# A decoder layer on one core: four buffers for rounded weight pieces, two turns moved to the second block, and scores ahead of the transposes of the rounded x

### What is the reference?

```python
x = layernorm(x + attn(x))            # 16 heads of 32; softmax(q1 k1) - lam * softmax(q2 k2), times v, times o_w
x = layernorm(x + xattn(x, ctx, seg)) # 375 context rows; latent keys (128) + rope (64); window k in [seg - 8, seg]
x = layernorm(x + ffn(x))             # gate, up, down with F = 1408

# ffn: weights and activations are rounded to fp8 values with one scale per row
w_scale = max(abs(W[:, idx]), axis=1) / 448;  qw = fp8(W / w_scale)
t = silu(g) * u;                              y = qlinear(t, w_down)
```

### Which lines change?

`Pieces` gets four buffers. The two new ones lie in the storage of `gate_s`, which holds the gate's scales in the second block, so `gate_s` is allocated on all 128 partitions and its first 112 rows are used as before. Pieces 32 and 33 are turned by SyncE in the second block, behind the loads of the scales, which wait for the turns of pieces 30 and 31 out of the storage that they fill. TensorE's wait ahead of the first product with `down_w` covers the last four pieces. In the fused turns the scores of the next batch are issued ahead of the transposes of the rounded x.

```diff
-        self.qt = [sb(f"qt{k}", [P, D], BF16) for k in range(2)]
+        self.qt = [sb(f"qt{k}", [P, D], BF16) for k in range(2)] + spare
-        self.turn_out = [sem(f"turn_out{k}") for k in range(2)]
+        self.turn_out = [sem(f"turn_out{k}") for k in range(4)]
...
-        magic_sub(dve, self.qt[p % 2][:, 0:width], y, bits).then_inc(self.quant, 1)
+        magic_sub(dve, self.qt[p % 4][:, 0:width], y, bits).then_inc(self.quant, 1)
...
-        return 16 * sum(self.tiles(q) for q in range(p % 2, p + 1, 2))
+        return 16 * sum(self.tiles(q) for q in range(p % 4, p + 1, 4))
...
-            sp.dma_start(dst, self.qt[p % 2][:, h * P:(h + 1) * P], transpose=True).then_inc(self.turn_out[p % 2], 16)
+            sp.dma_start(dst, self.qt[p % 4][:, h * P:(h + 1) * P], transpose=True).then_inc(self.turn_out[p % 4], 16)
...
-        gate_s = keep("gate_s", [T, F])
+        gate_sf = keep("gate_s", [P, F])
+        gate_s = gate_sf[0:T]
...
+            spare = [gate_sf[:, k * (D // 2):(k + 1) * (D // 2)].bitcast(BF16) for k in range(2)]
+            pieces = Pieces(sb, sem, chain, ident, identb, per_max, spare)
...
                     turn_piece(s)
-                for p in (STEPS, STEPS + 1):
-                    turn_piece(p)
                 sp.wait_ge(drain_act, drains_until(place["S", ()])[1])
...
-                    if p >= 2:
-                        dve.wait_ge(pieces.turn_out[p % 2], pieces.turned(p - 2))
+                    if p >= 4:
+                        dve.wait_ge(pieces.turn_out[p % 4], pieces.turned(p - 4))
...
                 sp.wait_ge(scales_out, 16)
+                for p in (STEPS - 2, STEPS - 1):
+                    sp.wait_ge(pieces.turn_out[p % 4], pieces.turned(p))
                 for s_, rows in ((gate_s, scales_gu[0]), (up_s, scales_gu[1]), (down_s, scales[2 * FC:2 * FC + DC])):
...
+                for p in (STEPS, STEPS + 1):
+                    pieces.turn(sp, p, gate_w, up_w, down_w)
                 for b in range(B):
...
-                        for p in (STEPS, STEPS + 1):
-                            pe.wait_ge(pieces.turn_out[p % 2], pieces.turned(p))
+                        for p in range(STEPS - 2, STEPS + 2):
+                            pe.wait_ge(pieces.turn_out[p % 4], pieces.turned(p))
...
+                    if b + 1 < B:
+                        scores(b, b + 1, (b - 1, "QR" if b else "QR1"))
                     if b > 0:
                         turn_rounded_x(b)
-                    if b + 1 < B:
-                        scores(b, b + 1, (b - 1, "QR" if b else "QR1"))
```

More of the change, by code:

```diff
@@ L92, with __init__ @@
 class Pieces:
-    def __init__(self, sb, sem, chain, ident, identb, per_max):
+    def __init__(self, sb, sem, chain, ident, identb, per_max, spare):
         self.chain, self.ident, self.identb, self.per_max = chain, ident, identb, per_max
@@ L364, in build @@
             sinv = sb("sinv", [T, HG, 2])
-            pieces = Pieces(sb, sem, chain, ident, identb, per_max)
+            spare = [gate_sf[:, k * (D // 2):(k + 1) * (D // 2)].bitcast(BF16) for k in range(2)]
+            pieces = Pieces(sb, sem, chain, ident, identb, per_max, spare)
             ring = ps("proj_ps", [P, 2, 512])
@@ L1077, in _ @@
                 sp.wait_ge(scales_out, 16)
+                for p in (STEPS - 2, STEPS - 1):
+                    sp.wait_ge(pieces.turn_out[p % 4], pieces.turned(p))
                 for s_, rows in ((gate_s, scales_gu[0]), (up_s, scales_gu[1]), (down_s, scales[2 * FC:2 * FC + DC])):
-                    sp.dma_start(s_[:].rearrange("t (u n) -> t u n", n=P), rows.unsqueeze(0).broadcast_to([T, *rows.shape])).then_inc(scales_in, 16)
+                    sp.dma_start(s_[:, :].rearrange("t (u n) -> t u n", n=P),
+                                 rows.unsqueeze(0).broadcast_to([T, *rows.shape])).then_inc(scales_in, 16)
+                for p in (STEPS, STEPS + 1):
+                    pieces.turn(sp, p, gate_w, up_w, down_w)
                 for b in range(B):
```

### What did one profiled run look like?

One profiled execution on the slowest core, in us unless ns is written; L12 is line 12 of the kernel. 1 busy time (PEld: TensorE's weight loads), 2 busy tenths in 40 slices (PEclk: granted clock), 3 DMA queues, 4 the chain that ended last, 5 costly groups with the idle time before them and its releaser, 6 DMA issues.

```text
span 710.2 us, 11605 instructions
## 1 busy us (share of the span) xinstructions
PE 634.2 (89%) x4489; PEld 463.1 (65%) x4489; DVE 521.1 (73%) x835; ACT 337.7 (48%) x771; POOL 219.8 (31%) x195
## 2 busy tenths in 40 slices
PE   5979998999989997749999999999999999997853
PEld 5769964886778653338868858587585876745331
DVE  1877859989989886542664497896979879777574
ACT  1657646557556665402514317354263743544333
POOL 2134431351063022036071352424534245020110
PEclk9999999999999998959999799999999999998975
DMA  8947491352245623042010100002010010000000
GB/s 298 408 133 204 135 167 49 91 120 78 60 114 113 215 86 102 16 123 58 1 45 1 46 1 23 23 1 60 0 48 11 15 46 1 14 0 14 0 14 26
DMA packets 39919, 52.53 MB, mean 74 GB/s; under 512 B 26010, under 2 KB 30401, under 8 KB 38329
## 3 DMA queue, kind: packets, MB, share of 16 engines
q1 hardware_dynamic: 32377, 34.50, 16.7%
q0 software_dynamic: 7488, 17.29, 9.7%
HBM read 43.25 MB, written 4.16 MB: 67 GB/s over the span
## 4 chain that ended last, share of the span: by engine, by line
PE 39%; DVE 9%; ACT 6%; issue 1%; POOL 0%; DVEq 0%
PE ring L1224 14%; PE ring L1155 6%; PE ring L1242 4%; PE s_ps L1191 3%; PE ring L1161 3%; PE s_ps L1186 3%; PE ring L1143 2%; PE ring L1262 1%; ACT k_r L1343 1%; ACT hq_t L1403 1%; PE ring L1214 1%; DVE w_in L84 1%; DVE hq L89 1%; ACT mask L1368 1%; PE ring L1177 1%
## 5 line engine op out<-in xcount | busy, mean ns | idle before, releaser
L640 PE MATMUL proj_ps<-x_t,w_in 128*128 128x224 f32 x512 | 107.4, 364 | 7.2 <-DMA w_in<-in_w_qk 7.1
L256 POOL DMA_INDIRECT rows_kv<-key_table,row_idx x64 | 64.3, 1004 | 152.6 <-PE ring L1214 94.5
L1224 PE MATMUL ring<-w_in,oc_t 128*112 128x512 f32 x256 | 111.3, 592 | 0.0
L640 PEld LDWEIGHTS proj_ps<-x_t,w_in 128*128 128x128 f32 x512 | 95.9, 193 | 10.9 <-issue 7.0
L837 ACT ACTIVATE prob<-score_ps,smax 112x112 f32<-112x112 f32 x256 | 66.1, 367 | 54.7 <-DVE smax L911 54.7
L1224 PEld LDWEIGHTS ring<-w_in,oc_t 128*112 128x112 f32 x256 | 45.1, 177 | 61.0 <-issue 60.5
L1098 POOL TENSOR_TENSOR w_in<-w_in,up 112x1024 f32<-112x1024 f32 (+1 forms) x14 | 29.0, 2093 | 107.9 <-ACT w_in L1378 107.9
L911 DVE TENSOR_REDUCE smax<-score_ps 112x8 f32<-112x896 f32 x32 | 34.8, 1087 | 17.0 <-PE score_ps L661 16.7
L1475 DVE SCALAR_TENSOR_TENSOR xprob<-outside,s_ps 112x1024 f32<-112x1024 bf16 x8 | 9.8, 1221 | 45.9 <-PE s_ps L1191 45.9
L1382 ACT ACTIVATE up<-w_in,hs 112x1408 f32<-112x1408 f32 x7 | 10.3, 1468 | 69.6 <-DVE hs L1512 69.6
L135 POOL DMA_INDIRECT raw<-in_w_gate,order x11 | 16.3, 1482 | 78.7 <-ACT summ L159 73.0
(11 more groups left out here) (172 smaller groups left out, 1364.8 us busy)
## 6 DMA issues: line engine op xcount, KB each, us to landing
rows_kv<-in_ctx_t SPq DMA_DIRECT2D x8, 750.0 KB, 5.2
w_in<-in_w_o SPq DMA_DIRECT2D x4, 1024.0 KB, 5.1
w_in<-in_w_qk SPq DMA_DIRECT2D x3, 1024.0 KB, 14.5
raw<-in_w_down POOLq DMA_DIRECT2D x4, 704.0 KB, 7.3
key_table<-key_rows POOLq DMA_DIRECT2D x8, 281.2 KB, 7.4
x_t<-in_x_t SPq DMA_DIRECT2D x4, 448.0 KB, 4.8
x_all<-in_x SPq DMA_DIRECT2D x1, 1792.0 KB, 11.7
out<-x_all SPq DMA_DIRECT2D x8, 224.0 KB, 2.2
```

Of the source, the lines that this page charges most:

```text
L256: pool.indirect_dma_start(rows_kv[half][:, t, :], None, table[:], bass.IndirectOffsetOnAxis(row_idx[:, b * NT + t:b * NT + t + 1], 0))\
L640: mm = pe.matmul(r[:, i * 2 * T:(i + 1) * 2 * T], wqk[:, j, 2 * e + i, c, :], x_t[pair % 2][:, c, :], start=(c == 0), stop=(c == DC - 1))
L1224: mm = pe.matmul(r[0:T, :], oc_t[:, h].rearrange("p g q -> p (g q)"), wvo[:, h, :], start=(h == 0), stop=(h == NH - 1))
```

### How long did it take before?

| what | value |
|---|---|
| time, median of 3 runs | 714.87 us (706.05 to 715.79) |
| the profiled execution: its time, and the span in the trace | 712.06 us, 710.2 us |
| TensorE busy, matmuls | 634.2 us, 89% of the span |
| VectorE busy | 521.1 us, 73% |
| ScalarE busy | 337.7 us, 48% |
| GpSimd busy | 219.8 us, 31% |
| mean granted TensorE clock | 0.950 of full speed |
| end of the first block | at 310.8 us |

### What was predicted before the run?

The prediction took TensorE, busy 89% of the span, to bound the kernel. Its terms, 7.3 + 4.4 + 2 + 1 = 14.7 us off 714.87, gave about 700 us, range 692 to 710.

### What happened to the run time?

The kernel now needs 3.4% less time.

The changed kernel takes 686.47 us (median of 4 runs, 684.12 to 687.45) against 712.88 us of the kernel before in the same comparison. The ratio is 0.9663, with a 95% interval from 0.9615 to 0.9712: some 24 us less, where 14.7 us were forecast. The profiled execution took 686.94 us, its span is 685.1 us.

What follows compares the result with a forecast made beforehand.

Steps and rivals of the forecast that it cites:

- Fused turns: Second block's fused turns: scores cover TensorE's 1.8 us wait for the rounded x, less an exposed copy; 1 us net.
- First block: First block: four buffers remove VectorE's two long waits, passed to TensorE as 6.3 us, plus about 1 us of followers.
- End of the first block: First block's end: with the last two turns moved, about 4.4 us of TensorE's 9.2 us idle goes, 4.8 us left.
- Clock behind that end: Second block's start: a shorter idle may spare some low-clock loss in x weights and query matmuls; 2 of about 4 us.
- Exposed copy: Fused turns where no query work follows the transposes: their copy is exposed, counted within the 1 us net.
- The way to a slower time: Second block's start: seven moved transfers, 8.5 us, delay gathers and loads while removed first-block waits become others; about 719 us.

### Why was the prediction wrong?

The direction, the places in the first block and the shorter idle were foretold; the size was not. The time fell by 24 us to 686.5 us, outside the range of 692 to 710. The step of the prediction that failed is the one on the fused turns (the turns of the second block, in which the work of three batches is interleaved): it counted 1 us for putting the scores ahead of the transposes of the rounded x, and this was worth 9.3 us. A second term, the gain from four buffers, was sized too small, 7.3 us for 11.1 us. (Below, a step of the kernel is one round of the first block's scores, turn b a round of the second block's loop; their times are differences of the starts of the same matmuls in the traces.)

- **Fused turns, forecast 1 us.** The prediction said that TensorE waited only 1.8 us in the fused turns for the rounded x. It took the one row of waits that carries VectorE's name. The first of those waits, 2.15 us in turn 1, stood under the name of a ScalarE copy that ended 0.03 us after the rounding and that the transposes did not need. Behind it the transposes, the scores and the first product of the query work ran at a mean granted clock of 0.57, 11.8 us in place of 6.9 us. With the scores ahead of the transposes the wait is covered and the stretch runs at 1.00: 7.24 us, and another 2.0 us from turn 1 to turn 5, where the four later waits stood. This is the largest single cause of the miss. It is shown both ways: with the old order put back in turn 1 alone, the changed kernel takes 692.6 us, with wait and low clock (0.56) as before; with the new order as the only change, the stretch from the first join of heads to the gate products of turn 1 is the short one, 34.94 us for 42.18 us. In all eight traces it goes together: the four kernels with the wait of 2.15 us take 42.2 us there, the four without it 34.9 us, each kind with either length of idle at the first block's end.
- Turn 1 is the one turn with such a wait. By the program it has no transposes of hidden values and no product with `down_w` ahead of the rounded x; from turn 2 on these take 0.7 and 2.6 us, and in turns 2 to 5 the wait was 0.3 us each. That this is the reason fits the times, but no run tried it.
- **First block, forecast 7.3 us.** VectorE's two waits for a buffer whose rounded piece was still being turned did go, as foretold, but removing them was worth 11.1 us: 4.79 us at step 3 and 6.27 us at step 10. At step 3 the idle of 1.9 us was followed by smaller waits of 1.8 and 0.7 us for late copies. Behind the idle of 4.4 us at step 10 the mean granted clock was 0.72 over the next 6 us, and eight products with `w_out` took 5.13 us in place of 3.60 us after the change. The forecast gave about 1 us for what follows. With four buffers as the only part of the change the kernel takes 700.7 us, 1.2% less than before.
- **End of the first block, forecast 4.4 us.** With the last two pieces turned in the second block, TensorE's idle fell from 9.2 to 4.7 us as forecast. With these two turns put back into the first block the changed kernel takes 690.8 us, 4.4 us more.
- **Clock behind that end, forecast 2 us.** The prediction hoped that a shorter idle would spare part of the low clock behind it. In the two traces that gave 0.5 us: the first sixteen query matmuls take 3.73 us behind 9.2 us of idle and behind 4.7 us, the next sixteen 1.71 and 1.18 us. Nor does the idle's length decide it: over the eight traces the first sixteen take 3.73 us in three (two with 9.2 us of idle, one with 4.7 us) and 2.01 us in five (two with 9.2 us, three with 4.7 us). What decides it stays open.
- **Exposed copy.** It is there: in turn 6, where no query work follows, TensorE now waits 0.6 us for the copy of the rounded x, in place of 0.7 us for the rounded x itself.
- The way to a slower time, that the turns moved into the second block hold up its start, did not come: from the start of the second block to the first join takes 50.14 us for 50.66 us.

At step 10 the kernel before stood and then ran its products slowly (start, duration, engine, line, idle before and its releaser); the stretch from 109.9 to 115.9 us has a granted clock of 0.72:

```profile
109.91 0.79 PE L670 MATMUL att_ps<-ident,att 112*112 112x112 f32 x4 [4.36 <-DVE att L924]
110.50 5.13 PE L691 MATMUL proj_ps<-w_out,o_t 128*112 128x512 f32 x8
```
```profile
109.90:115.90 6.00, 5.99 (x22) 2.53 (x22) 5.76 (x11) 4.22 (x13) 0.53 (x1) 0.72 0.09 20
```

The same transposes and products in the kernel after:

```profile
101.24 0.55 PE L671 MATMUL att_ps<-ident,att 112*112 112x112 f32 x4
101.63 3.60 PE L692 MATMUL proj_ps<-w_out,o_t 128*112 128x512 f32 x8
```

So the causes of the measured 25.1 us in the traces are 11.1 us from the four buffers, 9.3 us from the order of the scores in turns 1 to 5, and 4.5 us from turning the last two pieces in the second block; the small rest is spread.

The longer of VectorE's two waits for a turned piece, 6.8 us at step 10, may have its cause in the order of transfers. The timeline of the kernel before, SyncE's issues and VectorE's wait (start, duration of the issue, line):

```profile
85.50 0.33 SPq L525 DMA_DIRECT2D rows_kv<-in_ctx_t  x1
85.95 0.36 SPq L541 DMA_DIRECT2D x_all<-in_x  x1
86.35 5.29 SPq L185 DMA_TRANSPOSE up_w<-qt  x4
...
103.71 0.43 DVE L80 TENSOR_SCALAR mag<-mag 128x512 uint32<-128x512 uint32 x1 [6.81 <-DMA up_w<-qt]
```

The turn (`up_w<-qt`) was issued 0.4 us behind the load of x (1792 KB, 11.7 us to landing) and had landed only at 103.7, some 17 us later. The Trainium skill, DMA: Bandwidth & Descriptors, section "Queues, rings and completion order", says that what SyncE issues goes through one row of rings, one on each of the 16 DMA engines, and that each takes up its descriptors in ring order; the trace agrees so far as the turn landed behind the load. That the load is the cause was not tried by moving it, so it is not shown.

### What carries over to other kernels?

Price a wait of TensorE with what follows it: read the granted clock of the stretch behind each wait, and add what those matmuls lose. And where a wait is for several things at once, look which of them the instruction really needed last; two candidates that end within 0.03 us can hide the one that a change moves. Two buffers more for a slow transfer removed a wait whose length differed from kernel to kernel, from 6.8 to 9.4 us in the four traces with two buffers.

### What did the hardware show beyond what was expected?

A wait of 2.15 us was followed by 11.8 us at a mean granted clock of 0.57, in the kernel before and again, at 0.56 over 11.7 us, in the kernel with the old order in turn 1. For 10.2 us of it the clock was at the lower of its two levels. At step 3 of the kernel before, waits of 1.9, 1.8 and 0.7 us were followed by a stretch at 1.00, and the wait of 4.4 us at step 10 by 6 us at 0.72, that is 3.4 us at the lower level. With the scores ahead as the only part of the change, step 3 had waits of 0.8, 1.8 and 0.7 us, and there the clock was at the lower level for 3.4 us (50.3 to 53.7 us):

```profile
50.30:53.70 3.40, 3.39 (x32) 2.83 (x32) 1.57 (x2) 1.69 (x7) 3.00 (x4) 0.50 0.98 400
```

So the length of a wait alone does not tell here what follows it. The Trainium skill, TensorE: Matmul & The Clock Gate, section "HAM oscillation — how this bites in real kernels", describes a kernel whose waits, some 3 to 5 us each, send TensorE back to the low clock so that the next work starts slow. The trace agrees for the wait of 4.4 us; the wait of 2.15 us is shorter than those and still had the longer low stretch behind it, 10.2 us for 3.4 us, and by that measurement a shorter wait can cost more.

With two buffers the times scatter more: 706 to 716 us for the kernel before, against 684.1 to 687.5 us for the kernel after and 700.5 to 701.6 us for four buffers alone. Over all eight kernels the runs of one lie 5.6 to 10 us apart with two buffers and 0.6 to 3.3 us with four, though from different numbers of runs. The varying wait at step 10 would give such a scatter; with one trace for each kernel this is not shown run by run.
